# The transposes of the FFN's relu rows go behind the next batch's second maxima products on TensorE

### Which function is being tuned?

```python
Q = (layernorm(x) @ Wq.T).reshape(B, xN, 16, 16)
K, V = split((ctx @ Wkv.T).reshape(B, 77, 2, 16, 16))
attn = softmax(einsum('bqhd,bkhd->bhqk', Q, K) * SCALE)
x = x + einsum('bhqk,bkhd->bqhd', attn, V).reshape(B, xN, 256) @ Wo.T
xf = layernorm(x).reshape(-1, 256)
out_shared = square(relu(xf @ Ws1)) @ Ws2          # 256 -> 128 -> 256
prob = trunc(onehot-weighted softmax of the top 2 of xf @ Wr)
out_routed = einsum('ted,te->td', experts(xf), prob)
x = x + out_shared + out_routed
```

### Which lines change?

The call of `maxima_scores(a, 1)`, the second pair of maxima products of batch `a`, stands ahead of the transposes of `hr` on TensorE instead of behind them. No instruction is added or taken away, the waits stay with their instructions, and the lists of the other engines are as they were.

```diff
                     project(M1, ynT, w1r, h_done)
                 values(4)
+                maxima_scores(a, 1)
                 if f.exists:
 
                     if d.exists:
...
                     for t in range(2):
                         last = nc.tensor.transpose(M0[:, t * P:(t + 1) * P], hr[:, t, :], ident[:, :])
                     last.then_inc(hT_done, 1)
-                maxima_scores(a, 1)
                 values(5)
```

### Where does the old version spend its time?

The page is one execution under the profiler, slowest core; times in us unless marked ns, Lnnn a source line. Parts: engine busy times, 40 slices in busy tenths (PEclk is TensorE's granted clock), DMA queues, the critical chain, the costliest instruction groups (busy, mean ns, idle before and its releaser), DMA issues.

```text
span 516.1 us, 14552 instructions
## 1 busy us (share of the span) xinstructions
PE 453.7 (88%) x4300; PEld 387.4 (75%) x4300; DVE 389.0 (75%) x882; ACT 314.0 (61%) x692; POOL 256.9 (50%) x396
## 2 busy tenths in 40 slices
PE   6476789988999999999999999999999999998873
PEld 4354668877888888888888888888888888886752
DVE  5565676877888888878888888888878888877547
ACT  2424555764766676667776766666676667775631
POOL 4441455543666665555555555566665555522320
PEclk9967887998999999999999999999999999998896
DMA  8786999999898898889988889888888988876001
GB/s 232 214 215 148 257 266 273 310 260 235 196 227 208 215 226 210 218 220 229 220 226 208 210 207 231 215 203 221 207 219 204 219 224 224 206 199 140 22 21 42
DMA packets 136340, 106.12 MB, mean 206 GB/s; under 512 B 48240, under 2 KB 134352, under 8 KB 136176
## 3 DMA queue, kind: packets, MB, share of 16 engines
q1 hardware_dynamic: 136304, 105.67, 81.2%
HBM read 58.65 MB, written 41.22 MB: 194 GB/s over the span
## 4 chain that ended last, share of the span: by engine, by line
PE 54%; DVE 15%; issue 12%; DMA 6%; ACT 6%; SPq 2%; DVEq 2%; POOL 1%; POOLq 0%; ACTq 0%
PE M L892 16%; PE M L934 11%; PE psA L876 7%; DVE nm L701 5%; DMA qst<-mh 5%; PE psS L837 5%; PE psO L858 4%; PE M L883 3%; DVE ost L736 3%; DVE pl L690 2%; PE M L998 2%; ACT hr L574 2%; DVE on L726 2%; PE psA L970 2%; DVE rden L721 1%
## 5 line engine op out<-in xcount | busy, mean ns | idle before, releaser
L690 DVE TENSOR_TENSOR pl<-psS,ph 128x512 f16<-128x512 f32 x192 | 122.7, 639 | 37.6 <-ACT psS L530 37.6
L701 DVE TENSOR_REDUCE nm<-psA 128x8 f32<-128x616 f32 x128 | 101.9, 796 | 33.5 <-PE psA L876 33.5
L528 ACT ACTIVATE ph<-psS 128x512 f16<-128x512 f32 x192 | 106.3, 554 | 30.4 <-PE psS L837 29.2
L530 ACT ACTIVATE psS<-psS 128x512 f32<-128x512 f32 x192 | 107.2, 558 | 0.0
L837 PE MATMUL psS<-qst,kst 128*128 128x256 f32 x352 | 96.8, 351 | 5.8 <-DMA qst<-mh 5.1
L421 POOL TENSOR_SCALAR ve<-mv 128x2 f32<-128x2 f32 x32 | 6.1, 191 | 153.4 <-DVE mv L715 153.3
L858 PE MATMUL psO<-vh,ph 128*128 128x34 f16 (+1 forms) x704 | 75.3, 181 | 7.3 <-DVE pl L690 7.2
L876 PE MATMUL psA<-kbd,qh 128*128 128x308 f32 x256 | 68.6, 351 | 13.2 <-DVE nm L701 12.2
L472 POOL TENSOR_TENSOR kbd<-kT,headmask 128x616 fp32r<-128x616 f32 x64 | 76.8, 1221 | 4.0 <-DMA kT<-kt_scratch 4.0
L858 PEld LDWEIGHTS psO<-vh,ph 128*128 128x128 f16 x704 | 57.6, 96 | 22.5 <-DVE pl L690 7.8
L858 PE MATMUL psO<-vh,pl 128*128 128x34 f16 (+1 forms) x704 | 73.1, 178 | 0.0
(11 more groups left out here) (99 smaller groups left out, 825.2 us busy)
## 6 DMA issues: line engine op xcount, KB each, us to landing
qst<-qt_scratch SPq DMA_DIRECT2D x32, 576.0 KB, 5.1
qt_scratch<-qh SPq DMA_DIRECT2D x64, 256.0 KB, 2.4
qst<-qt_scratch SPq DMA_DIRECT2D x32, 480.0 KB, 6.7
X<-in_x SPq DMA_DIRECT2D x32, 256.0 KB, 6.4
qt_scratch<-ql SPq DMA_DIRECT2D x32, 256.0 KB, 2.5
out<-ost SPq DMA_DIRECT2D x32, 256.0 KB, 4.9
qst<-mh SPq DMA_DIRECT2D x32, 176.0 KB, 3.7
kt_scratch<-X SPq DMA_DIRECT2D x3, 1232.0 KB, 9.2
```

Source lines behind the costliest of these rows:

```text
L528: nc.scalar.activation(ph[:, e, 0:n, :], src, ACT.Exp, scale=SCALE)
L530: nc.scalar.activation(src, src, ACT.Exp, scale=SCALE).then_inc(ph_ready, 1)
L690: nc.vector.tensor_tensor(pl[:, e, 0:n, :], psS[e][:, 0:n * S].rearrange("p (n q) -> p n q", n=n), ph[:, e, 0:n, :], ALU.subtract).then_in ...
L701: nc.vector.tensor_reduce(nm[:, t, 8 * h:8 * h + 8].rearrange("p (g h) -> p g h", g=2), src, AX.X, ALU.max, negate=True).then_inc(max_read ...
```

### How long did it take before?

| what | value |
|---|---|
| time, median of 3 runs | 517.97 us (517.12 to 519.02) |
| the profiled execution's own time | 518.02 us |
| its span | 516.1 us |
| TensorE matmul busy | 453.7 us (88%) |
| VectorE busy | 389.0 us (75%) |
| ScalarE busy | 314.0 us (61%) |
| GpSimd busy | 256.9 us (50%) |
| window 120 to 445 us: TensorE, VectorE, ScalarE busy | 308.62, 264.81, 221.54 of 325.00 us |
| same window: granted TensorE clock, share of DMA engines' time | 0.99, 0.89 |

### What happened to the run time?

Run time went down by 1.1%.

The changed kernel takes 512.43 us (median of 4 runs, 511.31 to 512.98) against 518.35 us (median of 4 runs) for the kernel before: a ratio of 0.9886 with a 95% interval of 0.986 to 0.9912, some 5.9 us less. Compared once more beside the experiments, the two took 512.38 and 517.53 us, a ratio of 0.9919 (0.9888 to 0.9949). The forecast was 511 us, between 507.5 and 517.

A forecast was written before the change was run, and what follows sets the result against it. TensorE was taken to bound the steady part, its products busy 308.62 of 325.00 us. The hole's 8.6 us less about 1.5 us left 7 us of gain, so 511 us, 8 times in 10 between 507.5 and 517.

The forecast's parts named there:

- The pair of maxima products starts in the hole: On TensorE, the pair moved into the relu wait holds it some 0.29 us, so the transposes start only 0.05 us later.
- The last value products and the next scores come 0.27 us earlier: On TensorE, these come 0.27 us earlier; VectorE's last reduction, which starts its denominators and normalised rows, also comes earlier.
- The second FFN product moves forward by about 0.27 us: On TensorE, this product would move from 273.98 to about 273.7, still behind hT, ready near 273.55.
- Over 32 steps the hole is worth 32 x 0.27 = 8.6 us: TensorE's 0.27 us wait for ScalarE's relu, counted as saved in all 32 steps: 8.6 us.
- About 1.5 us off for both ends and for transfers: Deduction of about 1.5 us for end steps, where other waits rule, and transfers like the mask rows' load; leaves 7 us.
- The strongest way to the other side: Earlier scores wait 1 us for the mask rows' load in some 14 steps: about 523 us; slower by over 0.5%: 0.07.

### Why the prediction came out right, and where its sum was off

The main cause of the result: TensorE's transposes of the relu rows waited 0.27 us in every regular step for ScalarE's relu, and the second maxima products, moved ahead, do their 0.3 us of work in that hole. In the 24 regular steps, from the fourth relu to the 28th, the kernel went from 330.67 to 327.00 us, and in a second pair of traces from 330.67 to 326.64. With the wait for the relu taken away altogether and the old order kept, the same 24 steps took 326.50 us: the change took nearly all that this wait had to give.

- The pair of maxima products starts in the hole, and the transposes start about 0.05 us later: right, and they do not start later at all. They start 0.53 us behind the relu's start before and after; the pair costs them nothing.
- The last value products and the next scores come 0.27 us earlier, and VectorE's last reduction comes earlier too: right in kind, and both are needed. In ordinary steps the scores came 0.12 to 0.25 us earlier and the reduction 0.4 to 0.5. VectorE's first low part of the next batch waits for two paths, TensorE's scores with ScalarE's exponentials, and VectorE's own reduction, denominators and normalised rows; before the change the low part followed the second, only 0.10 us behind the end of the first. In each of the 24 regular steps, before and after, the next relu came 10.76 to 10.78 us behind that low part, so the low part's start is what a step wins. With the reduction alone made early and the hole left, the low part came 0.07 us earlier and a step took 13.63 us against 13.70. With the new order on TensorE but the reduction held back to 1.34 us behind the relu's start, the low part came 0.08 to 0.17 us later and the whole gain was gone: 517.77 us. With both early it came 0.19 to 0.32 us earlier and an ordinary step takes 13.39 to 13.47 us. The forecast named both but priced TensorE's path alone.
- The second FFN product moves forward by about 0.27 us and stays behind `hT`, its input: it hardly moved. In an ordinary step it started 1.55 us behind the relu's start before and 1.50 after, just behind `hT`, which is done at 1.37. With the transposes freed of the relu it came 0.1 to 0.2 us sooner than that and the steps were no shorter, so this costs nothing.
- Over 32 steps the hole is worth 32 x 0.27 = 8.6 us: this is the term that was mis-sized. In the 24 regular steps the gain was 3.7 to 4.0 us, some 0.16 us a step. Twelve ordinary steps gave about 0.24 us each, 2.9 together, and the last two of the 24 gave 0.4. The loop over the batches runs four steps a round, and the three steps behind its later branches back gave nothing (14.13 and 14.12 us). The first seven of the 24, one of them behind a branch back too, gave only 0.35 to 0.8 us together, because in three to six of them the scores now waited 0.06 to 0.57 us for the load of the mask rows or in issue time; before the change they did so in one. In the last four steps of the run no batch is left whose products could fill the hole.
- The steps behind a branch give nothing because, by the records, the start of their scores is set by TensorE's sequencer and not by its products. It takes up the branch 0.78 us behind the relu's start, just after VectorE's last low part of the step is done, needs 0.21 us for it and goes through the waits of the scores, which start at about 1.53 us in the old order and the new. With the changed kernel's loop run in rounds of eight, one branch back instead of four, three of the long steps fell to between 13.56 and 13.65 us, so the branch makes them long (its one branch left took 3.64 us, and the whole kernel 518.16); that the low part is what holds the sequencer was not tried by itself. The forecast read its durations from just such a long step and took it for an ordinary one. The Trainium skill says in "Advanced Engine Details and Errata", section "Sequencer Loop", that the sequencer pushes engine instructions into a queue, where they wait for their semaphores, and works on control instructions itself. The trace agrees: before the change the queued maxima products still ran beside the branch and left 0.15 us of idle time ahead of the scores, after it they are done earlier and 0.45 us are left.
- About 1.5 us off for both ends and for transfers: too little for the regular steps. That the total still came near the forecast (512.4 against 511 us) is partly luck: 1 to 2 us of the gain lie outside the regular steps, and the traces do not tie them to the change. The part up to the fourth relu took 134.46 and 132.62 us in two traces of the kernel before, and 133.47 and 134.77 in two of the changed one.
- The strongest way to the other side, waits of 1 us for the load of the mask rows in some 14 steps: it did not come. Between 120 and 445 us the scores waited for that load four times in the changed kernel, 1.8 us together, against once for 1.7 us before. In the first seven of the 24 steps the earlier scores did meet it two or three times, and never before the change, which is part of why those steps gave little.

### What carries over to other kernels?

When an engine with a full list waits a little in every step for one result, look for work further down its list whose inputs are there long before and that lasts about as long as the wait; moving it ahead can cost the waiting work nothing, as it did here. Then follow every path out of the moved work to where they meet again, since the step shortens only by what the later of them gains: here TensorE's scores and VectorE's reduction both had to come earlier, and with either one left late, most or all of the gain was missing. Read the wait's worth from an ordinary step, and count only the steps in which the work to be moved exists and nothing else, a loop's branch or a transfer, sets the same start.

### What did the runs show of the hardware that was not expected?

TensorE's branch back took about 0.21 us (median 208 ns of five, the shortest, 76 ns, being the one that left the loop) in a loop of four batches, while the branches of ScalarE, GpSimd and SyncE took 0.04 to 0.05 us and VectorE's 0.06. The Trainium skill, "Advanced Engine Details and Errata", section "Control Flow Timing", gives about 108 ns for a compare-and-branch; on TensorE the trace shows twice that, on the other engines half.

With eight batches in the loop that branch took 3.64 us, four packets ran on the instruction queues meanwhile (around a branch back of the loop of four there were none), and those queues' packets in the whole run grew from 36 to 75 (17 and 19, against 37 and 38). This looks like instructions loaded again on the way back; that they were the loop's own was not tried. The Trainium skill, "Advanced Engine Details and Errata", section "ISA Cache", gives TensorE 128 KB for instructions and 256 instructions to 16 KB. By it, as an estimate, the 266 matmul and weight-load records of a step make some 17 KB, so four steps (68 KB) fit and eight (136 KB) do not; the one long branch agrees with that.

Times of one and the same kernel before spread from 513.68 to 519.45 us on one chip, as wide as the change is large, though its regular steps repeat to 0.02 us: in the two traces of it the difference lies in the first and last parts.
